# Earlier filter tables, two accumulator planes, six PSUM rooms and a share of the comparison matrices on ScalarE in the tail of an edge-sorted segment sum

**Profiler page.** How to read it: one execution, slowest core, us unless ns; L and a number is a source line. 1 busy time by engine, 2 the same in 40 slices (tenths; PEclk the granted TensorE clock), 3 DMA queues, 4 the chain that set the end, 5 groups by cost and what they waited for, 6 DMA issues and landing times. The chain is left out here.

```text
span 4573.6 us, 99807 instructions
## 1 busy us (share of the span) xinstructions
PE 3385.4 (74%) x23396; PEld 2823.0 (62%) x23396; DVE 2845.2 (62%) x7939; ACT 1637.2 (36%) x2837; POOL 3239.8 (71%) x3402
## 2 busy tenths in 40 slices
PE   6667777777677777677667676677689888888876
PEld 5666666666566666666556666566555566666664
DVE  5677665656466666666445555555544577777776
ACT  3232232322223323233223223332365565655613
POOL 6777777777677777777677777777577777777720
PEclk8898898899798998998888888888865799999999
DMA  8777777776677777777555555555433566666763
GB/s 257 168 187 185 182 186 185 186 186 176 150 180 182 186 187 181 185 184 184 143 145 152 152 150 152 151 151 151 123 90 92 139 170 166 173 167 167 171 160 98
DMA packets 730807, 752.43 MB, mean 165 GB/s; under 512 B 124399, under 2 KB 632328, under 8 KB 730590
## 3 DMA queue, kind: packets, MB, share of 16 engines
q0 software_dynamic: 146432, 382.32, 30.9%
q1 hardware_dynamic: 474398, 315.72, 29.7%
q10 hardware_dynamic: 109888, 53.39, 4.1%
HBM read 584.33 MB, written 166.72 MB: 164 GB/s over the span
## 5 line engine op out<-in xcount | busy, mean ns | idle before, releaser
L730 POOL DMA_INDIRECT G<-B_table,idx x2496 | 2382.2, 954 | 813.3 <-issue 724.0
L1083 PE MATMUL PO<-hot,M 128*128 128x126 f32 x9984 | 1463.4, 308 | 101.6 <-ACT M L910 98.7
L1083 PEld LDWEIGHTS PO<-hot,M 128*128 128x128 f32 x9984 | 1385.6, 222 | 191.5 <-ACT M L910 131.0
L1786 DVE TENSOR_TENSOR M<-PX,G 128x1024 f32<-128x1024 f32 x624 | 763.5, 1224 | 930.9 <-DMA G<-B_table,idx 852.3
L910 ACT ACTIVATE M<-M 128x1024 f32<-128x1024 f32 x624 | 659.6, 1057 | 1904.7 <-DVE M L1786 1898.4
L733 POOL DMA_INDIRECT sorted_messages<-G,idx x832 | 806.8, 970 | 284.2 <-issue 215.3
L1103 PE MATMUL PX<-A,hotT 126*128 126x256 bf16 x2496 | 421.9, 296 | 369.5 <-DVE M L1786 339.6
L1103 PEld LDWEIGHTS PX<-A,hotT 126*128 126x128 bf16 x2496 | 238.3, 104 | 457.9 <-issue 306.2
L1354 PE MATMUL PT<-M,hT 128*128 128x128 f32 x2496 | 365.1, 293 | 113.0 <-DVE agg L2110 80.6
L1354 PEld LDWEIGHTS PT<-M,hT 128*128 128x128 f32 x2496 | 316.1, 199 | 159.4 <-issue 66.1
L1749 DVE TENSOR_SCALAR hotT<-rel,node_of 126x512 bf16<-126x512 bf16 x834 | 315.5, 378 | 23.7 <-PE PO L1335 14.1
(11 more groups left out here) (255 smaller groups left out, 3670.8 us busy)
## 6 DMA issues: line engine op xcount, KB each, us to landing
rel<-relative_targets SPq DMA_DIRECT2D x834, 126.0 KB
hT<-sorted_messages SPq DMA_DIRECT2D x312, 258.0 KB
sorted_messages<-inv ACTq DMA_DIRECT2D x404, 129.0 KB
G<-B_table,idx POOLq DMA_INDIRECT x2496
A<-A_table SPq DMA_DIRECT2D x624, 63.0 KB
A_table<-node_w SPq DMA_DIRECT2D x96, 192.0 KB
sorted_messages<-G,idx POOLq DMA_INDIRECT x832
B_table<-node_w SPq DMA_DIRECT2D x96, 128.0 KB
```

What stands on the lines that cost most here:

```text
L730: pool.indirect_dma_start(out=G[:, u, j * H:(j + 1) * H], out_offset=None, in_=B_d[l][:, :], in_offset=at).then_inc(s_G[u], 16)
L1083: mm = pe.matmul(PO[:, s, h * WIN3:(h + 1) * WIN3].rearrange("p (r w) -> p r w", r=3), M[:, s, j * H + h * P:j * H + (h + 1) * P], hot[:, ...
L1786: dve.tensor_tensor(out=M[:, u % 2, :], in0=PX[:, 0:2, :].rearrange("p b f -> p (b f)"), in1=G[:, u, :], op=ALU.add).then_inc(s_add, 1)
```

**Old kernel.**

| what | value |
| --- | --- |
| measured, median of 3 | 4578.47 us |
| the profiled execution's own time | 4575.36 us |
| its span | 4573.6 us, mean granted TensorE clock 0.88 |
| busy: PE, DVE, ACT, POOL | 3385.4, 2845.2, 1637.2, 3239.8 us |
| filter stage: first and last scatter (POOL L733) | 3320.7 and 4382.9 us, a scatter each 1.27 us |
| tail, 4388.7 to 4507 us: a slot each | 1.52 us |
| tail, 4425 to 4450 us: PE, DVE busy | 17.54, 18.75 of 25 us |
| the same stretch: granted clock, DMA share, GB/s | 1.00, 0.68, 168 |
| output stage, 4525 to 4550 us: PE busy, granted clock | 25.00 of 25 us, 1.00 |

**Reference program.**

```python
h   = x @ W_in2f
Wij = (softplus(edge_attr_20 @ W_f1 + b_f1) - LOG2) @ W_f2 + b_f2
Wij = Wij * edge_weight[:, None]
x_ij = h[dst] * Wij                                      # one row of 128 per edge
agg = jax.ops.segment_sum(x_ij, src, num_segments=6250)  # src is not sorted
y   = (softplus(agg @ W_o1 + b_o1) - LOG2) @ W_o2 + b_o2
out = layernorm(x + y)
```

**Change tried.** The first loads of the filter stage (`fbuf`, `rcut`, places) are issued before the last two node tiles' filter rows are stored, into buffers moved to `hT` and plane 2 of `agg`; ScalarE loads its table of functions there too. The second half of a slot is added to plane 1 of `agg`, so that the two additions no longer wait for each other, and the first output product sums both planes. In the tail the products go round six PSUM rooms instead of two, VectorE reads the addresses of three slots at once, and every third slot's comparison matrix is built by ScalarE as relu(1 - |place - n|). The diff, cut to its core:

```diff
+THREE = SLOTS // 2
@@ buffers
-        zone = agg[:, 1:3, :].rearrange("p a n -> p (a n)")
-        part = lambda n, dt=F32: part_of(zone, n, dt)
-        fbuf = part(UNROLL * GROUP)[0:RBF, :].rearrange("p (s e) -> p s e", s=UNROLL)
+        part = lambda n, dt=F32: part_of(agg[:, 2, :], n, dt)
+        at_f = SLOTS * TILES * ROW
+        fbuf = hT[0:RBF, at_f:at_f + UNROLL * GROUP].rearrange("p (s e) -> p s e", s=UNROLL)
...
+        last_bank = [PX[:, 2, :], PX[:, 3, :], PX[:, 0, :], PX[:, 1, :], PT[:, 0, :], PT[:, 1, :]]
@@ SyncE
+            def first_filter_loads():
+                sp.wait_ge(N.u, (LAYERS - 1) * NB + NB - 2)
+                for u in range(UNROLL):
+                    load_f(0, u)
+                sp.wait_ge(N.mean, (LAYERS - 1) * NB + NB - 2)
+                sp.dma_start(rcut_t, rcut).then_inc(s_rcut, 16)
+                sp.wait_ge(s_spill, 32)
+                sp.dma_start(loc_place_b, route_d).then_inc(s_back, 16)
...
-                            for t in range(LOOPED - 2, NB - 1):
-                                store_filter_rows(t)
+                            store_filter_rows(LOOPED - 2)
+                            store_filter_rows(LOOPED - 1)
+                            first_filter_loads()
+                            store_filter_rows(NB - 2)
                             store_filter_rows(NB - 1, last_work)
...
-                sp.wait_ge(N.mean, LAYERS * NB)
-                sp.wait_ge(N.zero, LAYERS * NB)
-                sp.dma_start(rcut_t, rcut).then_inc(s_rcut, 16)
-                sp.wait_ge(s_spill, 32)
-                sp.dma_start(loc_place_b, route_d).then_inc(s_back, 16)
-                sp.dma_start(node_base[0:1, :], base_d).then_inc(s_back, 16)
@@ ScalarE
+            def hot_nodes(r, u):
+                g = r * SLOTS + u
+                act.wait_ge(s_row[u], 16 * (r + 1))
+                act.wait_ge(s_seg1, g - 2)
+                for j in range(TILES):
+                    last = act.activation(hot128[:, u % 3, j, :], iota_t, ACT.Abs, scale=-1.0,
+                                          bias=sorted_rows[:, u, j, D:ROW])
+                last.then_inc(s_habs, 1)
+                act.wait_ge(s_habs, (r - (ROUNDS - LAG)) * 2 + u // THREE + 1)
+                act.activation(hot128[:, u % 3, :, :], hot128[:, u % 3, :, :], ACT.Relu, scale=-1.0,
+                               bias=1.0).then_inc(s_hotA, 1)
+            for u in (THREE - 1, SLOTS - 1):
+                hot_nodes(ROUNDS - LAG, u)
+            with act.Fori(ROUNDS - LAG + 1, PARTS * SUM_ROUNDS, 1) as r:
+                for u in (THREE - 1, SLOTS - 1):
+                    hot_nodes(r, u)
@@ TensorE
-            pe.wait_ge(s_hlo, NB)
             def filter_step(i, u):
...
+                if isinstance(g, int) and g < 1:
+                    pe.wait_ge(s_hlo, NB)
...
+            def sum_last(r, u):
+                g = r * SLOTS + u
+                if u % THREE < 2:
+                    pe.wait_ge(s_hot128, r * 4 + (ROUNDS - LAG) * 2 + u // THREE * 2 + u % THREE + 1)
+                else:
+                    pe.wait_ge(s_hotA, (r - (ROUNDS - LAG)) * 2 + u // THREE + 1)
+                pe.wait_ge(s_half, g - SLOTS + 1)
+                pe.wait_ge(s_acc1, g - SLOTS + 1)
+                for j in range(TILES):
+                    mm = pe.matmul(last_bank[u][:, j // 2 * P:(j // 2 + 1) * P], sorted_rows[:, u, j, 0:D],
+                                   hot128[:, u % 3, j, :], start=(j % 2 == 0), stop=(j % 2 == 1))
+                mm.then_inc(s_seg1, 1)
             with pe.Fori(ROUNDS - LAG, PARTS * SUM_ROUNDS, 1) as r:
                 for u in range(SLOTS):
-                    sum_sorted(r, u)
+                    sum_last(r, u)
...
-                pe.matmul(PX[:, k % 2, :], wo1[:, :], agg[:, 0, k * CHUNK:(k + 1) * CHUNK],
-                          start=True, stop=True).then_inc(s_o1, 1)
+                for h in range(2):
+                    mm = pe.matmul(PX[:, k % 2, :], wo1[:, :], agg[:, h, k * CHUNK:(k + 1) * CHUNK],
+                                   start=h == 0, stop=h == 1)
+                mm.then_inc(s_o1, 1)
@@ VectorE
+                first, second = (agg[:, h, bass.ds(b, P)] for h, b in enumerate(bases))
                 dve.wait_ge(s_seg1, g + 1)
                 if not (isinstance(g, int) and g < 1):
+                    dve.wait_ge(s_half, g)
                     dve.wait_ge(s_acc1, g)
-                first, second = (agg[:, 0, bass.ds(b, P)] for b in bases)
                 dve.tensor_tensor(out=first, in0=first, in1=PT[:, u % 2, 0:P], op=ALU.add).then_inc(s_half, 1)
-                dve.wait_ge(s_half, g + 1)
                 dve.tensor_tensor(out=second, in0=second, in1=PT[:, u % 2, P:2 * P], op=ALU.add).then_inc(s_acc1, 1)
+            def add_last(r, a):
+                _, bases = nc.values_load_multi_w_load_instructions(
+                    node_base[0:1, bass.ds(2 * (r * SLOTS + a), 2 * THREE)], engines=[mybir.EngineType.DVE], ...)
+                return [[agg[:, h, bass.ds(bases[2 * k + h], P)] for h in range(2)] for k in range(THREE)]
+            def last_sums(r, u, sums):
+                g = r * SLOTS + u
+                dve.wait_ge(s_seg1, g + 1)
+                dve.wait_ge(s_half, g)
+                dve.wait_ge(s_acc1, g)
+                dve.tensor_tensor(out=sums[0], in0=sums[0], in1=last_bank[u][:, 0:P], op=ALU.add).then_inc(s_half, 1)
+                dve.tensor_tensor(out=sums[1], in0=sums[1], in1=last_bank[u][:, P:2 * P], op=ALU.add).then_inc(s_acc1, 1)
...
-            with dve.Fori(ROUNDS - LAG, PARTS * SUM_ROUNDS, 1) as r:
-                for u in range(SLOTS):
-                    hot_nodes(r, u)
-                    add_sorted(r if u >= 2 else r - 1, (u - 2) % SLOTS)
+            with dve.Fori(first_last + 1, PARTS * SUM_ROUNDS, 1) as r:
+                for a in (0, THREE):
+                    for u in range(THREE):
+                        if u < THREE - 1:
+                            hot_nodes(r, a + u)
+                        if u == 0:
+                            sums = add_last(r if a else r - 1, THREE - a)
+                        last_sums(r if a else r - 1, THREE - a + u, sums[u])
```

More of the change, by code:

```diff
@@ L226, in build @@
         taken[0] = 0
-        zone = agg[:, 1:3, :].rearrange("p a n -> p (a n)")
-        part = lambda n, dt=F32: part_of(zone, n, dt)
-        fbuf = part(UNROLL * GROUP)[0:RBF, :].rearrange("p (s e) -> p s e", s=UNROLL)
-        a_b, e_b, l_b = part(GROUP), part(GROUP), part(GROUP)
+        part = lambda n, dt=F32: part_of(agg[:, 2, :], n, dt)
+        at_f = SLOTS * TILES * ROW
+        fbuf = hT[0:RBF, at_f:at_f + UNROLL * GROUP].rearrange("p (s e) -> p s e", s=UNROLL)
+        a_b, xj_far = (hT[:, at_f + k * GROUP:at_f + (k + 1) * GROUP] for k in (UNROLL, UNROLL + 1))
+        e_b, l_b = part(GROUP), part(GROUP)
         sp_b = part(2 * GROUP).rearrange("p (s e) -> p s e", s=2)
         xj_b = part(2 * GROUP).rearrange("p (s e) -> p s e", s=2)
-        xj_far = part(GROUP)
         rcut_t = part(TABLE)
@@ L237, in build @@
         iota_t = part(P)
-        node_base = part(HALVES, I32)
+        assert at_f + (UNROLL + 1) * GROUP <= (NB - 2) * P and taken[0] <= (NB - 2) * P
+        node_base = agg[:, 2, NPAD - HALVES:].bitcast(I32)
+        assert taken[0] <= NPAD - HALVES
         rows = G[:, :, 0:TILES * ROW].rearrange("p u (t w) -> p u t w", w=ROW)
@@ L346, in build @@
         s_std = sem("std_ready")
-        s_x1 = sem("x1_ready")
         s_x1p = sem("x1_transposed")
@@ L352, in build @@
         s_nt = sem("newton_step")
-        s_ot = sem("output_vector_step")
         s_hf = sem("hf_product")
@@ L390, in build @@
         s_hot128 = sem("bucket_nodes_hot")
+        s_hotA = sem("bucket_nodes_hot_by_scalar")
+        s_habs = sem("bucket_node_distances")
         s_seg1 = sem("x_ij_summed")
@@ L494, in edge_loads, with load_f @@
                         store_A_rows(l, i - BEHIND - 2)
+            def load_f(i, u):
+                g = i * UNROLL + u
+                if isinstance(g, int) and g >= UNROLL:
+                    sp.wait_ge(s_Z, g - UNROLL + 1)
+                sp.dma_start(fbuf[:, u, :], fT[:, bass.ds(g * GROUP, GROUP)]).then_inc(s_f[u], 16)
+            def first_filter_loads():
[6 more added lines that the diff above has]
+                sp.dma_start(loc_place_b, route_d).then_inc(s_back, 16)
             def load_window(l, g, u):
@@ L633, in _ @@
                 for u in range(UNROLL):
-                    load_f(0, u)
                     load_window(LAYERS, u, u)
                     load_rel(u + 2, (u + 2) % UNROLL)
+                sp.wait_ge(N.mean, LAYERS * NB)
+                sp.dma_start(node_base[0:1, :], base_d).then_inc(s_spill, 16)
                 with sp.Fori(1, LAG, 1) as i:
@@ L796, in zero_sums @@
                 act.wait_ge(N.z, l * NB + t + 1)
-                planes = 2 if l < LAYERS - 1 else 1
```

(59 more changed lines are left out.)

**After the run.** About level: a run takes 0.48% less time than it did.

The changed kernel takes 4556.78 us (median of 5 runs, 4550.97 to 4560.94) against 4578.47 us before: 21.7 us less, ratio 0.9952 with an interval of 0.9941 to 0.9963. The profiled execution has a span of 4555.0 us against 4573.6, 18.6 us less.

What follows compares the result with a forecast made beforehand. It took GpSimd's scatters to bound the filter stage, VectorE and TensorE handing over slots the tail, and TensorE the output; 8 + 29 - 11 = 26 us less gave 4552 us, range 4540 to 4566.

Steps and rivals of the forecast that it cites:

- Start: Last table store to first scatter: with inputs early, about 10 us of work remains, so 8 us less.
- Nothing was given back in between: Filter stage: at GpSimd's pace, a scatter each 1.27 us, it ends as much earlier as its first scatter starts.
- Tail: After the last scatter: 1.52 us a slot falls to 1.15 over 78 slots, 29 us less.
- the 0.23 us a slot for the comparisons that VectorE loses: Tail: VectorE loses a third of its 0.68 us comparisons, saving 0.23 us a slot.
- The other term, 0.2 us a slot for the wait between additions: Tail: the wait between a slot's two additions goes, saving about 0.2 us a slot.
- The base of that sum: Tail before the change: taken as 1.52 us a slot over the 78 slots after the last scatter.
- Output: Output stage, bound by TensorE: a second product of 0.86 us for each of 13 chunks, 11 us more.
- The slow outcome that was feared: Tail slots stay at 1.5 us, early loads eat the head start: 4590 us; slower by over 0.2% had chance 0.03.

**Why the prediction was right, and where its steps were not.**

The time was forecast at 4552 us and came out at 4556.78, 21.7 us less than before where 26 us less was expected. The total was near partly by luck: in the largest term, the tail, two errors cancelled. The main cause is that the two additions of a slot no longer wait for each other: with the tail's old program and only the second plane (and the early tables) kept, the tail fell from 132.2 to 113.1 us, 19.1 of the 25.9 us that the whole change took off it (the early tables have next to no share in the tail: with the loads put back it took 107.2 us against 106.3); with one plane put back in the changed kernel the tail rose from 106.3 to 125.7 us. Six PSUM rooms and the reads of addresses for three slots at once, with the sums three slots behind, were put to that old program together and brought the tail to 106.5 us, 6.6 us less; the share of ScalarE brought the last 0.2 us. The second plane's own price is the longer output stage, 9.3 us there (59.5 against 68.8), so that it nets about 10 us; putting one plane back cost 8.9 us in the medians.

- **Start: 8 us less forecast, 6.2 measured.** The mechanism was right: with the first loads of the filter stage put back alone to behind the last table store, the stretch from the last table store to the first scatter was 17.2 us against 11.8, and the kernel took 4565.56 us. The size was off because I gave 10 us to what remains; the next window could be loaded only 3.4 us after the store was issued (3306.51 to 3309.88), and its product waited until 3311.87.
- **Nothing was given back in between.** GpSimd's 832 scatters took 1061.6 us against 1062.2, so the head start reached the tail whole, as forecast.
- **Tail: 29 us less forecast, 25.9 measured, by a sum whose parts were wrong.** The sum took 1.52 us a slot before and 1.15 after, the 0.37 us between them coming from comparisons that ScalarE takes over and from a wait between additions that goes. The step that failed is the 0.23 us a slot for the comparisons that VectorE loses. With every comparison back on VectorE the kernel took 4554.63 us and a round 7.48 us against 7.47: the share of ScalarE is worth nothing. VectorE was not paced by the sum of its instructions there, but by its queue, which reads addresses and passes waits while a comparison runs. The other term, 0.2 us a slot for the wait between additions, was right or a little small: the second addition starts 0.20 us after the first instead of 0.42, and 19.1 us over 78 slots is 0.24 us.
- **The base of that sum was misread.** I took the tail before to end at 4507 us, 1.52 us a slot; it ended at 4515.1, so 126.4 us for 78 slots are 1.62 us. The changed tail took 4486.2 - 4385.6 = 100.6 us, 1.29 us a slot where I expected 1.15. Both were too low, and so the difference, 0.33 for 0.37, came out near by luck.
- **What bounds the changed tail was not among the things I named.** The forecast had TensorE, ScalarE's latency and the loads in view. It is the read of six addresses, 1.41 us for every second one; with its start moved to a multiple of 16 bytes in the table it took 0.60 us for eight words, and the tail fell by 8.0 us to 98.3. Only in that kernel are the loads and ScalarE's matrices on the path, with 32.7% and 28.2% of the chain.
- **Output: 11 us more forecast, 10.3 measured.** A second product of 0.86 us for each of 13 chunks on the engine that bounds the stage, as the trace before had it. About 0.6 us of the 10.3 is clock: the changed kernel was granted 0.73 of it from 4485 to 4490 us and needed 68.8 us for the stage; three kernels with the same stage and a granted clock of 1.00 at its start needed 68.2.
- **The slow outcome that was feared, 4590 us,** had the loads of the sorted rows unable to go faster than the 168 GB/s of before, or ScalarE's matrices late, and so no gain in the tail. The loads went at 217 GB/s in the changed tail (4425 to 4450 us) and at 234 in the kernel with the short reads.

What stays open: why the three layers ahead of the filter stage took 3.8 us longer in the profiled execution. The last table store differs by up to 5.9 us between the changed kernel and its variants, whose layers are alike, and there is one trace of the kernel before, so a small cost of the change in the layers isn't excluded; but the four stages behind them add up to 22.4 us less and the medians to 21.7. The kernel with the moved read and the one with two rooms have one time each, so that they rest on their traces' tails and not on their totals. How the 6.6 us divide between the six rooms and the reads in threes was not measured.

**What to carry to other kernels.**

Before giving an engine's work to another, look at which of its two streams ends last, its arithmetic or its queue of reads, waits and address sums: here a comparison of 0.68 us in the shadow of the queue was free, and taking it off brought nothing (7.48 and 7.47 us a round). A wait between two dependent additions was paid in full here, and a second accumulator takes it away at the price of one more product where the sums are used, which is worth working out from both stretches. Where an engine reads addresses from a table inside a loop, time each read by itself in the trace; here the same six words took 0.81 or 1.41 us.

**What the runs showed of the hardware.**

- A read of words from SBUF into VectorE's registers took 0.53 us for two words, 0.81 us for six words and 1.41 us for six words that start 24 bytes further in the table than those. Eight words that start 16 bytes further than the first read took 0.60 us, while that read stayed at 0.82. So where the read starts counted for more here than how many words it takes; the rule behind it was not tried further.
- A comparison of 0.68 us between two additions moved the second by only 0.28 us (0.71 to 0.99 us apart); in the chain the next instructions' waits pass while it runs.
- The timeline named TensorE for the 1.27 us before an addition, and the chain named the read of 1.41 us that ended 0.32 us before it. Shortening the read took the time away, so the chain was right.
- In the changed kernel TensorE stood idle for 2.4 us between the tail and the output stage; then the granted clock was 0.73 over 5 us, and a weight load took 0.34 us where it had taken 0.19. The same idle of 2.4 us came ahead of a granted clock of 0.66 over 5 us with every comparison on VectorE and with the loads put back. In the kernel with one plane 3.5 us of idle came ahead of 0.50 over 5 us. The four kernels with 0.8 to 1.4 us of idle at that place kept 1.00. A value of 0.50 is the lower of the clock's two levels, 1.2 GHz, and 1.00 the upper, 2.4 GHz.
